# A routed expert layer whose weighted results are added to the output by accumulating scatters

### Which function is being tuned?

```python
def _L3_ffn_ref(x, Wg, W, V, W2):
    B, S, D, F, E, K = (4, 512, 128, 512, 8, 2)
    gate_logits = jnp.einsum('bsd,de->bse', x, Wg)
    topv, topi = jax.lax.top_k(gate_logits, K)
    w = jax.nn.softmax(topv, axis=-1)
    gw = jnp.sum(w[..., None] * jax.nn.one_hot(topi, E, dtype=x.dtype), axis=-2)
    for e in range(n_experts):
        h = jax.nn.silu(jnp.einsum('bsd,df->bsf', x, W[e])) * jnp.einsum('bsd,df->bsf', x, V[e])
        ...
x = x + _L0_conv_ref(_gn(x), ...)
x = x + _L1_conv_ref(_gn(x))
t = _to_tokens(x)
t = t + _L2_attn_ref(_ln_t(t), ...)
t = t + _L2_ffn_ref(_ln_t(t), ...)
t = t + _L3_attn_ref(_ln_t(t), ...)
t = t + _L3_ffn_ref(_ln_t(t), ...)
```

### What was edited?

The epilogue is gone. Linear attention stores each group of tokens twice: to the table that the gathers read, and to the output. Routing puts each token's two weights (the first, and the second minus the first) beside its row in that table, so they arrive with the gather; VectorE picks the slot's weight and applies it where it copied the result out of PSUM. GpSimd's scatter then adds to the output (`compute_op=ALU.add`). Within one expert no token occurs twice, so neighbouring scatters may be under way together there; where the expert changes, a scatter waits for its neighbour. SyncE hands out the permissions: the first nine scatters go one by one, later ones wait for the last but one, and for the last one where `landed` says so. Token numbers now follow the order of the output.

Two more edits: the weight pieces are split at tiles 3, 7, 11, ... instead of 0 to 15 of the first expert stage, and in linear attention `combine_first` is the first item of VectorE's round.

```diff
+            out_rows = out.rearrange("(n t p) c -> n p t c", p=P, t=2)
             def store(n):
                 sp.wait_ge(tok_ready, n + 3)
-                sp.dma_start(token_rows[n, :, :, 0:C], T[:, 2 * n:2 * n + 2, :]).then_inc(rows_stored, 16)
+                for rows in (token_rows[n, :, :, 0:C], out_rows[n]):
+                    sp.dma_start(rows, T[:, 2 * n:2 * n + 2, :]).then_inc(rows_stored, 16)
...
-            pipeline(dve, [(-2, shifts), (0, features), (1, sums), (2, normalise), (-4, combine_first), (-4, moments),
+            pipeline(dve, [(-4, combine_first), (-2, shifts), (0, features), (1, sums), (2, normalise), (-4, moments),
...
-            sp.wait_ge(rstd_ready, 1)
-            sp.dma_start(rows[:, :, C:C + 2], stats[:]).then_inc(stats_stored, 16)
             sp.dma_start(moe.w_out[:], w_out_dram).then_inc(moe.weights_in, 16)
+            sp.wait_ge(weight_ready, 2)
+            sp.dma_start(rows[:, :, C:C + 4], stats[:]).then_inc(stats_stored, 16)
...
+            step(nc.vector.tensor_tensor(differs[:, 0:last], tile_expert[:, 0:last], tile_expert[:, 1:], ALU.not_equal))
+            nc.vector.scalar_tensor_tensor(moe.landed[:, 0:last], differs[:, 0:last], 16.0, rounds[:, 0:last],
+                                           ALU.mult, ALU.add)
...
+    def piece_at(self, tile):
+        i, rest = divmod(tile - 3, 4)
+        return i if rest == 0 and 0 <= i < self.pieces else None
...
+                sp.sem_inc(clear_to_store, 1)
+                for n in range(1, TILES_IN):
+                    if n <= RING:
+                        sp.wait_ge(stored[n - 1], 16)
+                    else:
+                        sp.wait_ge(stored[(n - 2) % RING], 16 * ((n - 2) // RING + 1))
+                        at_least = sp.value_load(moe.landed[0:1, n - 1:n], min_val=16, max_val=16 * (TILES_IN // RING + 1))
+                        sp.wait_ge(stored[(n - 1) % RING], at_least)
+                    sp.sem_inc(clear_to_store, 1)
                 for b in range(RING):
                     sp.wait_ge(stored[b], 16 * ((TILES_IN - b + RING - 1) // RING))
-                parts = moe.y_dram.rearrange("(p i t c) d -> i p t c d", t=STEP, p=P, c=moe.TOP)
-                for i in range(PARTS):
-                    sp.dma_start(ys[:, i * STEP:(i + 1) * STEP], parts[i]).then_inc(ys_in[i], 16)
...
+                pool.wait_ge(clear_to_store, n + 1)
                 nc.gpsimd.indirect_dma_start(
-                    moe.y_dram, bass.IndirectOffsetOnAxis(ap=at, axis=0),
-                    y[:, n % RING, :], None, bounds_check=TOK * moe.TOP - 1,
-                    oob_is_err=False).then_inc(stored[n % RING], 16)
+                    out, bass.IndirectOffsetOnAxis(ap=moe.scatter[:, n:n + 1], axis=0),
+                    y[:, n % RING, :], None, bounds_check=TOK - 1, oob_is_err=False,
+                    compute_op=ALU.add).then_inc(stored[n % RING], 16)
...
+                    nc.vector.scalar_tensor_tensor(
+                        w[:, n % 6:n % 6 + 1], xg[:, n % XRING, C + 3:C + 4], moe.second_choice[:, n:n + 1],
+                        xg[:, n % XRING, C + 2:C + 3], ALU.mult, ALU.add).then_inc(weighted, 1)
...
+                nc.vector.tensor_scalar(y[:, n % RING, :], Y(n), w[:, n % 6:n % 6 + 1], None, ALU.mult).then_inc(y_ready, 1)
```

More of the change, by code:

```diff
@@ L1292, in __init__ @@
         if streamed is None:
-            self.rows_dram = nc.dram_tensor(f"{tag}_token_rows", [TOK, C + 2], F32, kind="Internal").ap()
-            self.weight = k.sb(f"{tag}_weight", [P, Moe.TOP, TILES])
+            self.rows_dram = nc.dram_tensor(f"{tag}_token_rows", [TOK, C + 4], F32, kind="Internal").ap()
         else:
             self.weight, self.scattered, self.cleared = streamed.weight, streamed.scattered, streamed.cleared
-        self.y_dram = nc.dram_tensor(f"{tag}_results", [TOK * self.TOP, C], F32, kind="Internal").ap()
+        if streamed is not None:
+            self.y_dram = nc.dram_tensor(f"{tag}_results", [TOK * self.TOP, C], F32, kind="Internal").ap()
     def gather_rows(self, nc, n):
@@ L1310, in allocate_lists @@
             self.scatter = k.sb(f"{tag}_scatter", [P, self.SLOT_TILES], U32)
-            self.xg = k.sb(f"{tag}_xg", [P, 4, C + 2])
+            self.second_choice = k.sb(f"{tag}_second_choice", [P, self.SLOT_TILES])
+            self.landed = k.sb(f"{tag}_landed", [P, self.SLOT_TILES], I32)
+            self.xg = k.sb(f"{tag}_xg", [P, 4, C + 4])
             self.gathered = [k.sem(f"{tag}_gathered{b}") for b in range(4)]
@@ L1353, in low, with linear_attention @@
                              ALU.subtract).then_inc(self.low_ready, 1)
-def linear_attention(nc, top, wq_dram, wkv_dram, first, second):
+def linear_attention(nc, top, wq_dram, wkv_dram, first, second, out):
     T, ps, ident = top.T, top.ps, top.ident
@@ L1424, in _ @@
             sp.dma_start(wkv[:], wkv_dram).then_inc(w_in, 16)
-            token_rows = second.rows_dram.rearrange("(p n t) c -> n p t c", p=P, t=2)
+            token_rows = second.rows_dram.rearrange("(n t p) c -> n p t c", p=P, t=2)
+            out_rows = out.rearrange("(n t p) c -> n p t c", p=P, t=2)
             def store(n):
                 sp.wait_ge(tok_ready, n + 3)
-                sp.dma_start(token_rows[n, :, :, 0:C], T[:, 2 * n:2 * n + 2, :]).then_inc(rows_stored, 16)
+                for rows in (token_rows[n, :, :, 0:C], out_rows[n]):
+                    sp.dma_start(rows, T[:, 2 * n:2 * n + 2, :]).then_inc(rows_stored, 16)
             for n in range(1, N):
@@ L1436, in _ @@
                 store(n)
-            sp.wait_ge(rows_stored, 16 * N)
+            sp.wait_ge(rows_stored, 32 * N)
         @block.gpsimd
@@ L1893, in route @@
         logits = top.logits
-        stats = sb("row_stats", [P, TILES, 2])
+        stats = sb("row_stats", [P, TILES, 4])
         moment = sb("moment", [P, 2, TILES])
+        log_sum = sb("log_sum", [P, TILES])
+        rounds = sb("rounds", [P, TABLE])
+        differs = sb("differs", [P, SLOT_TILES])
         variance = sb("variance", [P, TILES])
@@ L1936, in route @@
         descending_ready, gather_ready = sem("descending_rd", "gather_rd")
+        log_sum_ready, weight_ready = sem("log_sum_rd", "weight_rd")
         gap_ready, ratio_ready, both_ready, count_ps, row_ready, table_ps = sem(
@@ L1951, in _ @@
         def _(sp):
-            rows = moe.rows_dram.rearrange("(p t) c -> p t c", p=P)
-            sp.wait_ge(rstd_ready, 1)
-            sp.dma_start(rows[:, :, C:C + 2], stats[:]).then_inc(stats_stored, 16)
             sp.dma_start(moe.w_out[:], w_out_dram).then_inc(moe.weights_in, 16)
+            rows = moe.rows_dram.rearrange("(t p) c -> p t c", p=P)
+            sp.wait_ge(weight_ready, 2)
+            sp.dma_start(rows[:, :, C:C + 4], stats[:]).then_inc(stats_stored, 16)
         @block.gpsimd
@@ L1982, in _ @@
             pool.wait_ge(up_to_ready, 1)
-            nc.gpsimd.iota(number[0:P // 2], pattern=[[1, TILES]], base=-MIDDLE, channel_multiplier=TILES, **whole)
-            nc.gpsimd.iota(number[P // 2:P], pattern=[[1, TILES]], base=1, channel_multiplier=TILES,
+            nc.gpsimd.iota(number[:, 0:TILES // 2], pattern=[[P, TILES // 2]], base=-MIDDLE, channel_multiplier=1, **whole)
+            nc.gpsimd.iota(number[:, TILES // 2:], pattern=[[P, TILES // 2]], base=1, channel_multiplier=1,
                            **whole).then_inc(consts_ready, 1)
             pool.wait_ge(consts_ready, 2)
+            nc.gpsimd.iota(rounds[:].rearrange("p (r b) -> p r b", b=8), pattern=[[16, TABLE // 8], [0, 8]], base=0,
+                           channel_multiplier=0, **whole).then_inc(consts_ready, 1)
+            pool.wait_ge(consts_ready, 3)
             nc.gpsimd.iota(tile_numbers[:], pattern=[[1, SLOT_TILES]], base=0, channel_multiplier=0,
                            **whole).then_inc(up_to_ready, 1)
+            first_weight, weight_step = stats[:, :, 2], stats[:, :, 3]
+            pool.wait_ge(ratio_ready, 1)
+            pool.wait_ge(weight_ready, 1)
+            step(nc.gpsimd.tensor_tensor(weight_step, ratio[:], first_weight, ALU.mult))
+            nc.gpsimd.tensor_tensor(weight_step, weight_step, first_weight, ALU.subtract).then_inc(weight_ready, 1)
             pool.wait_ge(stats_stored, 16)
@@ L2001, in _ @@
             nc.scalar.activation(ratio[:], rank[:], ACT.Exp).then_inc(ratio_ready, 1)
+            act.wait_ge(ratio_ready, 1)
+            nc.scalar.activation(log_sum[:], ratio[:], ACT.Ln, bias=1.0).then_inc(log_sum_ready, 1)
+            act.wait_ge(log_sum_ready, 1)
+            nc.scalar.activation(stats[:, :, 2], log_sum[:], ACT.Exp, scale=-1.0).then_inc(weight_ready, 1)
             act.wait_ge(consts_ready, 2)
@@ L2114, in _ @@
             step(nc.vector.scalar_tensor_tensor(target[:], token[:], float(MIDDLE), later[:], ALU.add, ALU.subtract))
[L2115 to L2120, removed]
+            nc.vector.tensor_tensor(moe.scatter[:], target[:], empty[:], ALU.add)
```

(52 more changed lines are left out.)

### What did one profiled run look like?

One profiled execution on the slowest core, in us unless ns is written; L12 is line 12 of the kernel. 1 busy time (PEld: TensorE's weight loads), 2 busy tenths in 40 slices (PEclk: granted clock), 3 DMA queues, 4 the chain that ended last, 5 costly groups with the idle time before them and its releaser, 6 DMA issues. The chain is left out here.

```text
span 792.4 us, 17718 instructions
## 1 busy us (share of the span) xinstructions
PE 695.4 (88%) x5041; PEld 523.8 (66%) x5041; DVE 542.4 (68%) x1778; ACT 417.0 (53%) x1114; POOL 397.1 (50%) x457
## 2 busy tenths in 40 slices
PE   3797988988888988689999767789899999999996
PEld 1454765666666654467888546675688888888872
DVE  7654875899999986477777379978544544445434
ACT  2241436788888862366555377752244444444435
POOL 4600424478888875146666500003377677766740
PEclk9899899999999999899999899998899999999998
DMA  6200000011111122364333233115111111111209
GB/s 217 63 2 11 18 1 1 14 42 56 46 52 49 49 67 79 111 183 117 86 92 86 69 101 90 41 54 109 28 41 46 46 48 46 48 48 45 52 20 318
DMA packets 52745, 53.29 MB, mean 67 GB/s; under 512 B 13475, under 2 KB 41515, under 8 KB 52400
## 3 DMA queue, kind: packets, MB, share of 16 engines
q1 hardware_dynamic: 43216, 34.45, 15.2%
q0 software_dynamic: 8864, 17.46, 7.6%
q10 hardware_dynamic: 576, 0.27, 0.1%
HBM read 30.40 MB, written 18.47 MB: 62 GB/s over the span
## 5 line engine op out<-in xcount | busy, mean ns | idle before, releaser
L2389 DVE TENSOR_TENSOR f_h<-ps,f_silu 128x512 f32<-128x512 f32 x71 | 49.0, 691 | 95.9 <-ACT f_silu L2339 95.9
L2228 POOL DMA_INDIRECT d_results<-d_y,d_xg x71 | 70.9, 999 | 58.2 <-DVE d_y L2395 31.1
L2339 ACT ACTIVATE f_silu<-ps 128x512 f32<-128x512 f32 x71 | 42.4, 597 | 109.6 <-PE ps L2278 109.5
L2228 POOL DMA_INDIRECT f_results<-f_y,f_scatter x71 | 71.8, 1011 | 47.1 <-issue 33.0
L1300 POOL DMA_INDIRECT f_xg<-f_token_rows,f_gather x71 | 69.0, 972 | 41.9 <-issue 19.5
L1174 DVE TENSOR_REDUCE negmax<-ps 128x2 f32<-128x512 f32 x128 | 82.3, 686 | 9.7 <-PE ps L988 8.2
L881 ACT ACTIVATE X<-ps 128x512 f32<-128x512 f32 x128 | 69.7, 601 | 26.7 <-PE ps L1007 26.6
L1828 POOL DMA_INDIRECT d_rows<-d_row_buffers,d_slot x64 | 63.6, 994 | 25.6 <-issue 14.6
L2299 PE MATMUL ps<-f_w_out,f_hT 128*128 x568 | 75.3, 275 | 0.6 <-DVE f_y L2395 0.6
L2299 PEld LDWEIGHTS ps<-f_w_out,f_hT 128*128 128x128 f32 x568 | 69.1, 192 | 0.8 <-issue 0.8
L2278 PE MATMUL ps<-f_w_high,f_x_high 128*128 x142 | 50.4, 437 | 0.0
(11 more groups left out here) (367 smaller groups left out, 1933.9 us busy)
## 6 DMA issues: line engine op xcount, KB each, us to landing
d_xg<-d_rows SPq DMA_DIRECT2D x71, 66.0 KB, 1.9
d_row_buffers<-T SPq DMA_DIRECT2D x32, 128.0 KB, 2.4
f_raw<-in_f_in SPq DMA_DIRECT2D x16, 256.0 KB, 2.8
e_yg<-d_results SPq DMA_DIRECT2D x16, 256.0 KB, 2.6
f_ys<-f_results SPq DMA_DIRECT2D x8, 512.0 KB, 6.5
X<-in_x SPq DMA_DIRECT2D x4, 512.0 KB, 5.4
d_raw<-in_d_in SPq DMA_DIRECT2D x8, 256.0 KB, 2.7
f_token_rows<-T SPq DMA_DIRECT2D x16, 128.0 KB, 2.2
```

What stands on the lines that cost most here:

```text
L2228: nc.gpsimd.indirect_dma_start(moe.y_dram, bass.IndirectOffsetOnAxis(ap=at, axis=0), y[:, n % RING, :], None, bounds_check=TOK * moe.TOP - ...
L2339: nc.scalar.activation(silu[:, n % 2, :], GATE(n), ACT.Silu).then_inc(silu_ready, 1)
L2389: nc.vector.tensor_tensor(h[:, n % 2, :], UP(n), silu[:, n % 2, :], ALU.mult).then_inc(h_ready, 1)
```

### How long did it take before?

| | |
|---|---|
| median of 3 runs | 795.34 us |
| profiled execution, its time | 794.18 us |
| its span | 792.4 us |
| TensorE busy | 695.4 us, 88% |
| VectorE busy | 542.4 us, 68% |
| ScalarE busy | 417.0 us, 53% |
| GpSimd busy | 397.1 us, 50% |
| DMA queue of GpSimd (q0) | 8864 packets, 17.46 MB |
| first scatter of the second expert stage | 574.7 us |
| last one | 771.1 us |

### Faster or slower?

Run time went up by 0.97%.

The changed kernel takes 804.81 us (median of 20 runs, 798.83 to 810.63), the kernel before 796.09 us (20 runs): ratio 1.0097, 95% interval 1.0071 to 1.0123. It is slower by about 1%, where 780 us were predicted. The profiled execution has a span of 803.0 us beside 792.4 us, a difference of 10.6 us where the medians differ by 8.7 us.

A forecast was written before the change was run, and what follows sets the result against it. TensorE was taken to set the second expert stage's pace at about 2.84 us per tile. Terms -17 (epilogue), +4 (waits), +1 (second store), -3 (pieces) gave -15 us, from 795.3 to 780 us, range 771 to 794.

The forecast's parts named there:

- GpSimd's slack: Second expert stage: GpSimd, busy 70 of 100 us, has perhaps a quarter of a microsecond per tile to spare.
- the rival: Second stage: 1.5 us adds or landing after 7 us replace TensorE as pace; about 810 us; slower by over 1%: 0.10.
- The waits: Second expert stage: scatters held for earlier ones delay later gathers; some slack is there, so charged +4 us.
- The serial start: First nine scatters run one after another, 4 us each against 2.84 us per tile; backlog grows to some 10 us.
- The landing of an add: Adding scatter reads the row before writing; estimated to land at 3.5 to 4.5 us instead of 2.3.
- The seven expert changes: Second expert stage, where the expert changes: waits cost about 1 us each, mostly absorbed.
- The epilogue: Kernel's end: 19 us of reading back, weighting, summing and storing go; tail ends near 775.5, about -17 us.
- The pieces: First expert stage: spreading the weight pieces lets TensorE, busy 16.1 of 20 us, reach 20.0; given -3 us.
- The second store: Linear attention: second store of each token group and the end of that stage, +1 us.

### Why was the prediction wrong?

**The main cause.** The prediction left TensorE as the pace of the second expert stage, at 2.84 us per tile. Its sum has no term for a longer scatter on GpSimd. The adding scatter costs GpSimd 1.58 us instead of 1.01, and since GpSimd also issues a gather per tile (0.99 us, and 0.30 us behind each of the two), one tile now takes it 3.18 us. With the adds sent to rows that never meet and without any wait the loop from first to last scatter took 217.1 us, against 196.4 before: +20.7 us. With plain writes in their place, all waits kept, it took 196.8 us and the kernel 764.3. With the adds kept but the gathers taken off GpSimd (SyncE loaded contiguous blocks of rows instead, and there were no waits) it took 195.9 us and the kernel 764.6. It is GpSimd's instruction time, not the memory work behind it.

The Trainium skill, Perfetto Trace Analysis, section "DMA Instruction — SWDGE (GPSIMD)", says that such an instruction's interval in a profile ends when its descriptors have been generated and not when the data has moved. The trace agrees as far as it reaches: with the gathers taken off GpSimd the instruction took 1.55 us and the landing came 3.3 us after its start. What the instruction does in that time no row shows. The queue's packets rose with the add from 8,864 to 16,816 at the same bytes and fell back without it, which would fit more descriptors to write; that this is what takes the 0.57 us was not tried by itself, so why the instruction is longer stays open.

**The price that stood in the losing case.** The prediction named this mechanism as the strongest way to the other side, at 1.5 us per scatter and about 810 us in all, and gave everything slower by over 1% a chance of 0.10. (The measured time, 0.7 to 1.2% slower by its interval, lies at the border of that and of "within 1%", which had 0.11.) It read GpSimd's slack as a quarter of a microsecond per tile, and that was right (0.25 us in the timeline). With so little slack any add that costs over 0.25 us more flips the pace; the forecast took the plain scatter's price for the adding one, though no row of the kernel before had an adding scatter in it. That is the step that failed.

That the measured 804.81 us comes near the rival's 810 is partly luck. The rival added 25 to 45 us to 780 us, which is 805 to 825. The loop did grow by 41.0 us, but half of that was waits, and the front gave back 10 us more than forecast.

**The waits.** They were charged +4 us and cost 20.3 us on top of the longer instruction (237.4 us of loop with them, 217.1 without). The serial start is 8.1 us of it: the first eight spacings add up to 33.65 us, without waits to 25.52. The landing of an add, expected at 3.5 to 4.5 us, was 3.38 us, but some 0.9 us from the landing to the next scatter's start has to be added, so that a step took up to 4.3 us where 4 were expected. That is near enough: the cost of a step was right, and its absorption was not. The seven expert changes were called mostly absorbed. Six stalls, of 0.9 to 2.8 us over the pace, make 8.5 us, and the tail with the seventh 3.7 us. The size was off for the same reason as above: a wait is absorbed only by an engine that can catch up. With plain scatters the start had waits too (spacings of 3.05 to 3.35 us), but GpSimd then ran at 2.60 us against TensorE's 2.84 and made them good. With the add it has no slack, and every wait stays in the sum. How much of waits as long as those of the add a faster GpSimd would make good is not shown: with plain scatters the waits were shorter too, 9.0 us in all against 23.5.

That permissions are needed at all is what the Trainium skill says in DMA: Bandwidth & Descriptors, "Rules for kernel authors": an accumulate reads its destination and writes it later, and a write that lands in between is lost. No run here let two adds meet, so none shows the loss.

**The epilogue.** Taking it out was forecast at -17 us and measured -18.1 us: 21.35 us from the last scatter's start to the end before, 3.26 us after.

**The pieces.** Spreading the weight pieces over the first expert stage was given -3 us; alone it took the kernel from 797.94 to 782.92 us, ratio 0.981 (0.9735 to 0.9885), and the stage from its first load to its last scatter from 126.3 to 114.4 us. The forecast was worked out from one window of 20 us, in which TensorE is idle for 3.9 us. The window before it has 4.0 us more, and the start of the stage was left out. In the old order the engines waited for the pieces' data. The tile of the loaded pieces in the kernel before, with the waits for the load and then for ScalarE's half of the split:

```profile
who waited for it (us, times):
  ACT f_w_high L1343: 13.1, 13
  DVE f_w_low L1352: 9.9, 11
```

With the pieces at tiles 3, 7, 11, ... alone, neither engine waited for them. The costliest of these waits was at the start, where VectorE and ScalarE work in order and had to take the first piece ahead of the second tile, before its data was there. VectorE in the kernel before:

```profile
331.51 0.69 DVE L1352 TENSOR_TENSOR f_w_low<-f_raw,f_w_high 128x512 fp32r<-128x512 f32 x1 [3.62 <-ACT f_w_high L1343]
```

It stood for 3.62 us before the stage had one result. With the pieces spread and nothing else changed, the first scatter of this stage starts at 328.0 us instead of 335.5 (3.1 us of the difference had arisen before the stage's first load), and from it to the last scatter it takes 105.1 us instead of 112.6.

**The second store** of the tokens and the end of that stage were given +1 us. The stretch with them took 113.4 us instead of 112.5, and 114.8 us in a kernel that has no second store, so the runs show no cost that differs from the spread between executions.

**The sum.** Predicted: -17 + 4 + 1 - 3 = -15 us. Measured in the profiled spans: -18.1 (epilogue) + 20.7 (GpSimd's pace) + 20.3 (waits) + 1.3 (first gather to first scatter, a term that the forecast did not have) - 13.5 (front: the pieces, 2.4 us of earlier difference, the second store) = +10.7 us, beside 803.0 - 792.4 = 10.6. The 1.3 us recur: from first gather to first scatter it takes 15.0 to 15.4 us in the four kernels whose gathered rows carry the weights and 14.1 to 14.2 in the two without; why stays open. The gain of the pieces has nothing to do with the scatters. Beside the kernel with the pieces spread alone, whose span is 780.2 us, the exchange of the epilogue for adding scatters costs about 23 us.

### What carries over to other kernels?

Before work is moved into an instruction of an engine, add up that engine's whole round, gaps included, and compare it with the pace: here 2.6 us of GpSimd's own time stood against 2.84 us of TensorE's, and an indirect DMA that took 0.57 us longer made a new bottleneck out of an engine that the page shows as half idle. A variant of an instruction (a scatter that adds) is not priced by rows of the plain one; where the slack is smaller than the doubt about the price, that case deserves much of the probability. And waits are free only on an engine that is faster than the pace: 9.0 us of them left 0.4 us in the loop with plain scatters. Once it is the pace, each of them adds in full.

### What did the runs show of the hardware?

- The adding indirect scatter of 128 rows of 512 bytes took GpSimd 1.55 to 1.64 us, the plain one 0.98 to 1.06 us, with the same destination and data, and it brought 7,952 more packets in 71 scatters, 112 each. Counted from its start, the plain one landed after 2.3 us (median). For the adding one the view of the changed kernel gives no median; the first adds of its chain landed after 3.31 to 3.40 us, and with the gathers taken off GpSimd and a table of their own as destination the adds had a median of 3.3 us.
- From the landing of one scatter to the start of the next that waited for it went 0.92 us (landing at 565.76, next start at 566.68 us), of which some 0.15 us lie in the steps of SyncE's and GpSimd's queues; nothing in the profile explains the other 0.76 us.
- Which instruction a row names as the releaser of a 0.30 us gap changed from tile to tile (issue, VectorE, SyncE); it was the same gap each time.
